# A split of row maxima into three bf16 parts: two GpSimd subtractions on upper halves, or four VectorE operations

## The chip, the core and the metric

The kernel runs on one core of a Trainium2 chip. The metric is the device time of one execution in microseconds, as the median of several runs. The core's engines run side by side, each with its own queue, and meet through semaphores: TensorE (PE; its weight loads are PEld), VectorE (DVE), ScalarE (ACT), GpSimd (POOL) and SyncE (SP), which issues all DMAs here.

## What is computed

Two transformer layers on x of 8 batches x 512 tokens x 128, in fp32, with 16 heads of 8:

```python
x = x + attn_a(layernorm(x), w1, b1, w2, b2)        # softmax attention, all keys
x = x + ffn(layernorm(x), w_gate, w_up, w_down)     # int32 weights / 127, silu(gate) * up
x = x + attn_b(layernorm(x), wq, wk, wv, wo)        # rope, causal
x = x + ffn(layernorm(x), w_gate, w_up, w_down)
```

Softmax needs the maximum of each query's scores over its keys. The kernel subtracts it inside the score product, so the maximum has to be given to TensorE in bf16, as a sum of three parts (high, mid, low) which together hold all its bits.

## The kernel before

Work is cut into 16 jobs, numbered 0 to 15: layer A's 8 batches, then layer B's. A job has 4 groups of 4 heads. A group has 4 quads: one quad is one key block of 128 for the four heads of a group. So a job has quads 0 to 15 (u in the code; g, kb = divmod(u, 4)). Some jobs run in a loop, the others are written out; every engine walks the same order (turns, body).

In quad u of a job TensorE computes, for group g, the transposed scores (scores_t, line 528, into ps_t), from which ScalarE takes the exponentials (line 668), and the product with the values (line 544, one quad behind). For the group two ahead it computes the plain scores (scores, line 515, into ps_s, two banks of a head pair each). VectorE reduces these to negated maxima (maxima, line 826, into negmax), two reductions per quad. A third kind of work is spread over the quads by tables, each step with a place (quad, half): SHIFTS, FRONT_A (normalize and project batch t + 2 of layer A), FRONT_B_IN_A and FRONT_B_IN_B (the same for layer B, with rope), TAIL_IN_A and TAIL_IN_B (output projection and feed-forward of the job before). All steps go through one PSUM bank, ps_step, so each waits until the one before has been read (step_bank).

When the last maxima of a group are there (kb = 3), VectorE splits them in split_maxima (lines 786 to 797): four operations on 128 x 16 numbers, each waiting for the one before, from negmax through negmax_rest into three column blocks of negmax_cols. In quads 1, 5, 9 and 13 TensorE transposes these columns (transpose_max, line 444; step "shift"), ScalarE copies 48 rows to shift_rows (line 647), and a DMA puts them under the queries of the group (line 347). scores_t of that group uses them from quads 4, 8, 12 and the next job's 0 on. TensorE's wait for the DMA stands at kb = 0:

```python
if kb == 0:
    pe.wait_ge(shift_loaded, 16 * (G * turn.job + g + 1))
```

VectorE's order in a quad is: maxima of pair 0, step of half 0, maxima of pair 1, at kb = 3 the split, step of half 1. Its steps in question: rest_part_a (line 771, writes qk_rest_A and frees the bank for the value projection v_A in quad 4), gate (line 810), up (line 815, frees the bank for v_B in quad 12 of layer A's jobs).

GpSimd's order by quads in layer A: 3 norm_1 of B (rstd_B line 937, centred_B line 944), then scale_attn (attn_t, line 999, waits for the reciprocals of the softmax sums to land by DMA), 4 norm_2 (line 950), 5 low_part of A (line 970), 6 norm_1 and 7 norm_2 of mid, 8 rope_1 (by_cos, by_sin), 9 rope_2, 11 rest_part_b (line 991), 14 low_part of B; copy_values (line 966) at each kb = 1. In layer B scale_attn stands in quad 5 and rope a quad later. rope_1, low_part and copy_values wait for other engines too.

## Time and profile before

| | before |
|---|---|
| median of 3 runs | 1023.75 us (1022.47 to 1028.21) |
| span of the profiled execution | 1025.9 us |
| PE busy | 932.3 us (91%) |
| DVE busy | 766.9 us (75%) |
| ACT busy | 602.1 us (59%) |
| POOL busy | 255.5 us (25%) |
| mean granted TensorE clock | 0.962 |

How its rows are read: a group row has line, engine, operation, output <- inputs, shape and count, then busy us and mean ns of one, then the engine's idle time just before and what ended it. A row of one line's or tile's view has min/median/max of the duration in ns and first and last start. A timeline row has start us, duration us, engine, line, operation; in brackets the idle time before it and what ended that. A row of the view of stretches has the stretch, its length, busy us (and instructions) of PE, PEld, DVE, ACT and POOL, then the granted clock, the share of DMA time and GB/s; its last row is the sum over all stretches asked for, and the mean.

### The profile page before, as it was taken

The numbers are of one execution on the slowest core, as the hardware profiler recorded it, in microseconds if no ns is written. First come the engines' busy times: TensorE is split into PE (matmuls) and PEld (weight loads), VectorE is DVE, ScalarE is ACT, GpSimd is POOL, SyncE is SP. The second block draws the span as 40 slices with busy tenths as digits, with TensorE's granted clock in tenths as the row PEclk, the third lists the DMA queues.
The fourth block names the chain that finished last, engine by engine and source line by source line (L and its number), as shares of the span: only waits on it lengthen the run. The fifth ranks groups of instructions, "written<-read, shape, count | busy, mean of one in ns | idle before, by whom it ended". The sixth has DMA issues, their size and how long they took to land.

```text
span 1025.9 us, 19869 instructions
## 1 busy us (share of the span) xinstructions
PE 932.3 (91%) x6208; PEld 414.5 (40%) x6208; DVE 766.9 (75%) x1281; ACT 602.1 (59%) x1290; POOL 255.5 (25%) x243
## 2 busy tenths in 40 slices
PE   2699999999988998998998999999999999999885
PEld 1223333333323333333333445555455555555432
DVE  6588878898888878888879577776767767676613
ACT  1157766667666566665666656565556555565650
POOL 3311221432523514412415125150101101020100
PEclk9579999999899899998999999999999999999997
DMA  3512121212202221221121211313121212121100
GB/s 107 157 31 71 50 55 35 56 45 65 62 24 77 51 54 42 53 65 35 35 55 46 58 46 39 81 38 90 42 60 37 63 34 66 31 72 25 45 19 23
DMA packets 44627, 54.81 MB, mean 53 GB/s; under 512 B 14368, under 2 KB 33312, under 8 KB 44576
## 3 DMA queue, kind: packets, MB, share of 16 engines
q1 hardware_dynamic: 44576, 54.16, 20.3%
q8 instruction: 28, 0.46, 0.2%
q14 instruction: 23, 0.19, 0.1%
HBM read 33.42 MB, written 15.20 MB: 47 GB/s over the span
## 4 chain that ended last, share of the span: by engine, by line
PE 55%; DVE 19%; issue 10%; DMA 6%; ACT 3%; POOL 3%; SPq 3%; DVEq 0%; POOLq 0%; ACTq 0%
PE ps_o L544 14%; PE ps_t L528 11%; PE ps_s L515 10%; DVE negmax L826 8%; PE ps_step L456 7%; PE ps_step L463 4%; DMA recip_cols<-recip 2%; DVE negmax_rest L793 2%; DVE negmax_cols L795 2%; ACT probs L668 2%; PE ps_step L435 2%; PE ps_step L429 2%; DVE negmax_cols L791 2%; PE ps_s L518 2%; PE ps_t L531 2%
## 5 line engine op out<-in xcount | busy, mean ns | idle before, releaser
L668 ACT ACTIVATE probs<-ps_t 128x512 f32<-128x512 f32 (+3 forms) x1024 | 475.2, 515 | 319.5 <-PE ps_t L528 165.7
L826 DVE TENSOR_REDUCE negmax<-ps_s 128x2 f32<-128x1024 f32 (+3 forms) x512 | 503.4, 1018 | 133.4 <-PE ps_s L518 69.8
L528 PE MATMUL ps_t<-qr,kr 99*128 99x512 bf16 (+3 forms) x1024 | 292.0, 346 | 5.3 <-ACT probs L668 2.5
L515 PE MATMUL ps_s<-kr,qr 96*128 96x512 bf16 (+3 forms) x1024 | 268.5, 350 | 25.6 <-DVE negmax L826 19.7
L544 PE MATMUL ps_o<-probs,vaug 128*32 128x512 f32 (+3 forms) x2048 | 237.6, 537 | 0.5
L528 PEld LDWEIGHTS ps_t<-qr,kr 99*128 99x128 bf16 x1024 | 89.5, 97 | 262.4 <-ACT probs L668 113.3
L515 PEld LDWEIGHTS ps_s<-kr,qr 96*128 96x128 bf16 x1024 | 97.0, 99 | 124.5 <-DVE negmax L826 43.5
L966 POOL COPY vaug<-v_all 128x128 f32 (+1 forms) x64 | 18.5, 291 | 346.9 <-PE ps_o L544 346.9
L531 PE MATMUL ps_t<-masks_b,identb 128*128 128x128 bf16 x512 | 103.1, 220 | 0.0
L518 PE MATMUL ps_s<-masks_b,identb 128*128 128x128 bf16 x512 | 98.9, 219 | 0.0
L544 PEld LDWEIGHTS ps_o<-probs,vaug 128*32 128x32 f32 x2048 | 40.6, 108 | 110.7 <-ACT probs L668 56.0
L810 DVE SCALAR_TENSOR_TENSOR gate_act<-tanh_g,ps_step 128x512 f32<-128x512 f32 x45 | 30.9, 686 | 38.9 <-ACT tanh_g L651 38.6
L518 PEld LDWEIGHTS ps_s<-masks_b,identb 128*128 128x128 bf16 x512 | 50.2, 98 | 1.3 <-issue 0.3
L456 PE MATMUL ps_step<-normed_t_mid,wu 128*128 128x512 f32 x90 | 49.1, 628 | 1.6 <-DVE gate_act L810 1.4
L531 PEld LDWEIGHTS ps_t<-masks_b,identb 128*128 128x128 bf16 x512 | 50.2, 98 | 0.7 <-issue 0.7
L456 PE MATMUL ps_step<-normed_t_mid,wg 128*128 128x512 f32 x90 | 48.9, 625 | 1.5 <-ACT shift_rows L647 1.5
L463 PE MATMUL ps_step<-wd,hidden 128*128 128x128 f32 x384 | 46.1, 277 | 2.2 <-DVE hidden L815 2.2
L463 PEld LDWEIGHTS ps_step<-wd,hidden 128*128 128x128 f32 x384 | 44.6, 192 | 3.9 <-DVE hidden L815 3.8
L801 DVE TENSOR_TENSOR x_all<-ps_step,x_all 128x512 f32 (+1 forms) x32 | 22.1, 690 | 30.8 <-PE ps_step L463 22.1
L937 POOL TENSOR_TENSOR rstd_mid<-var_eps_mid,minus_half 128x4 f32<-128x4 f32 x16 | 16.1, 1008 | 110.3 <-DVE var_eps_mid L755 110.3
L815 DVE TENSOR_TENSOR hidden<-ps_step,gate_act 128x512 f32<-128x512 f32 x45 | 30.9, 687 | 13.5 <-PE ps_step L456 13.5
L659 ACT COPY o_raw<-ps_o 128x512 f32<-128x512 f32 x64 | 37.8, 590 | 0.5 <-PE ps_o L544 0.5
(110 smaller groups left out, 755.6 us busy)
## 6 DMA issues: line engine op xcount, KB each, us to landing
parts_a<-qk_parts_A SPq DMA_DIRECT2D x16, 384.0 KB, 4.4
parts_b<-qk_parts_B SPq DMA_DIRECT2D x16, 384.0 KB, 4.4
o_cols<-o_raw SPq DMA_DIRECT2D x256, 16.0 KB
recip_cols<-recip SPq DMA_DIRECT2D x16, 256.0 KB, 3.3
qr<-parts_a SPq DMA_DIRECT2D x32, 96.0 KB
kr<-parts_a SPq DMA_DIRECT2D x32, 96.0 KB
qr<-parts_b SPq DMA_DIRECT2D x32, 96.0 KB
kr<-parts_b SPq DMA_DIRECT2D x32, 96.0 KB
```

The source lines that it names most:

```text
L456: nc.tensor.matmul(bank, w[:, 128 * hb:128 * hb + 128], normed_t["mid"][:, :], start=True, stop=True).then_inc(step_written, 1)
L463: mm = nc.tensor.matmul(ps_step[:, 128 * i:128 * i + 128], hidden[:, hb, 128 * i:128 * i + 128], wd[:, 128 * hb:128 * hb + 128], start=hb ...
L515: mm = nc.tensor.matmul(bank[:, n, 0:keys], qr[0:SH, g, j, 128 * qt:128 * qt + 128], kr[0:SH, g, j, 0:keys], start=True, stop=layer == LA)
L518: mm = nc.tensor.matmul(bank[:, n, keys - 128:keys], identb[:, :], masks_b[:, 0, :], start=False, stop=True)
L528: mm = nc.tensor.matmul(bank[:, q0:T], kr[0:KROWS, g, j, 128 * kb:128 * kb + 128], qr[0:KROWS, g, j, q0:T], start=True, stop=layer == LA)
L531: mm = nc.tensor.matmul(bank[:, q0:q0 + 128], identb[:, :], masks_b[:, 1, :], start=False, stop=True)
L544: mm = nc.tensor.matmul(ps_o[OROW * j:OROW * j + OROW, q0:T], vaug[:, g, kb, j, :], probs[:, kb % 2, j, q0:T], start=kb == 0, stop=kb == T ...
L659: nc.scalar.copy(o_raw[:, g % 2, :], ps_o[:, :]).then_inc(o_copied, 1)
L668: nc.scalar.activation(probs[:, kb % 2, j, q0:T], ps_t[j % 2][:, q0:T], ACT.Exp, scale=1.0 if layer == LA else float(DH) ** -0.5).then_inc ...
L810: nc.vector.scalar_tensor_tensor(out=gate_act[:, :], in0=tanh_g[:, :], scalar=1.0, in1=bank, op0=ALU.add, op1=ALU.mult).then_inc(step_read, 1)
L815: nc.vector.tensor_tensor(hidden[:, hb, :], bank, gate_act[:, :], ALU.mult).then_inc(step_read, 1)
L826: nc.vector.tensor_reduce(negmax[:, 2 * pair:2 * pair + 2, qt], ps_s[pair][:, :, 0:keys], AX.X, ALU.max, negate=True).then_inc(max_done, 1)
```

## The change

The maxima are written straight into one of two buffers of 128 fp32 words per partition (shift_words), by number of the group in turn. Part 0 is the maxima themselves; of each word the upper 16 bits, read in place as bf16 at a step of two, are the high part. GpSimd subtracts these from the words (part 1), and the upper halves of part 1 from part 1 (part 2). TensorE's transpose reads the upper halves of the 128 words. VectorE gets a wait for the shift rows of the group before it overwrites a buffer; TensorE waits for a count of 2 per split instead of 4. GpSimd's two subtractions stand at the end of its work for each quad with kb = 3. In the prologue the first split stands ahead of the two add_bias, the second behind them.

```diff
--- before.py
+++ after.py
@@ -177,10 +177,17 @@
         kr = sb("kr", [128, G, J, T], BF16)
         vaug = sb("vaug", [128, G, TT, J, OROW])
         probs = sb("probs", [128, 2, J, T])
-        negmax = sb("negmax", [128, J, TT])
-        negmax_rest = sb("negmax_rest", [128, J, TT])
-        negmax_cols = sb("negmax_cols", [128, 128], BF16)
-        negmax_parts = negmax_cols[:, 0:PARTS * J * TT].rearrange("p (s j q) -> p s j q", s=PARTS, j=J)
+        MAXES = J * TT
+        shift_words = sb("shift_words", [128, 2, 128])
+        shift_halves = shift_words[:, :, :].rearrange("p n c -> p (n c)").bitcast(BF16).rearrange(
+            "p (n c h) -> p n c h", n=2, h=2)
+
+        def max_part(n, part):
+            return shift_words[:, n, MAXES * part:MAXES * (part + 1)]
+
+        def upper_half(n, part):
+            return shift_halves[:, n, MAXES * part:MAXES * (part + 1), 1]
+
         shift_rows = sb("shift_rows", [PARTS * J * TT, 128], BF16)
         o_raw = sb("o_raw", [128, 2, T])
         o_cols = sb("o_cols", [128, T])
@@ -254,6 +261,7 @@
         rows_loaded = [sem(f"rows_loaded{g}") for g in range(G)]
         vaug_copied = sem("vaug_copied")
         shift_split = sem("shift_split")
+        words_zeroed = sem("words_zeroed")
         shift_loaded = sem("shift_loaded")
         o_copied = sem("o_copied")
         o_moved = [sem(f"o_moved{n}") for n in range(2)]
@@ -437,11 +445,12 @@
                                           start=True, stop=True)
                 mm.then_inc(step_written, 1)
 
-            def transpose_max(number_of_group, number):
+            def transpose_max(number_of_group, buffer, number):
 
                 step_bank(number)
-                pe.wait_ge(shift_split, 4 * (number_of_group + 1))
-                nc.tensor.transpose(ps_step_b[:, 0:128], negmax_cols[:, :], identb[:, :]).then_inc(step_written, 1)
+                pe.wait_ge(shift_split, 2 * (number_of_group + 1))
+                nc.tensor.transpose(ps_step_b[:, 0:128], shift_halves[:, buffer, :, 1],
+                                    identb[:, :]).then_inc(step_written, 1)
 
             def out_proj(turn, number):
                 step_bank(number)
@@ -498,7 +507,7 @@
                     project_hidden(wu, int(name[-1]), number)
                 elif name.startswith("shift"):
                     g = int(name[-1])
-                    transpose_max(G * turn.job + g + 1, number)
+                    transpose_max(G * turn.job + g + 1, (g + 1) % 2, number)
 
             def scores(layer, g, i, pair, number_of_group, job):
 
@@ -586,7 +595,7 @@
                     for pair in range(2):
                         scores(LA, g, qt, pair, g, 0)
                     if g == 1 and qt == 0:
-                        transpose_max(0, PROLOGUE.index("shift_first"))
+                        transpose_max(0, 0, PROLOGUE.index("shift_first"))
             pe.wait_ge(cast, CASTS)
             pe.wait_ge(loaded["rest"], 16 * REST_DMAS)
             turns(pe, body)
@@ -783,19 +792,6 @@
                     op = nc.vector.tensor_copy(dst, src)
                 op.then_inc(step_read, 1)
 
-            def split_maxima(number_of_group):
-
-                before = 4 * number_of_group
-                high, mid, low = (negmax_parts[:, n, :, :] for n in range(PARTS))
-                dve.wait_ge(max_done, 2 * TT * (number_of_group + 1))
-                nc.vector.tensor_copy(high, negmax[:, :, :]).then_inc(shift_split, 1)
-                dve.wait_ge(shift_split, before + 1)
-                nc.vector.tensor_tensor(negmax_rest[:, :, :], negmax[:, :, :], high, ALU.subtract).then_inc(shift_split, 1)
-                dve.wait_ge(shift_split, before + 2)
-                nc.vector.tensor_copy(mid, negmax_rest[:, :, :]).then_inc(shift_split, 1)
-                dve.wait_ge(shift_split, before + 3)
-                nc.vector.tensor_tensor(low, negmax_rest[:, :, :], mid, ALU.subtract).then_inc(shift_split, 1)
-
             def residual(b, number):
                 dve.wait_ge(step_written, number + 1)
                 nc.vector.tensor_tensor(x_all[:, b, :, :], ps_step[:, :].rearrange("p (i d) -> p i d", i=TT),
@@ -823,7 +819,8 @@
                 qt = query_tile(layer, i)
                 keys = last_key(layer, qt)
                 dve.wait_ge(s_ready, number + 1)
-                nc.vector.tensor_reduce(negmax[:, 2 * pair:2 * pair + 2, qt], ps_s[pair][:, :, 0:keys],
+                first = TT * 2 * pair + qt
+                nc.vector.tensor_reduce(max_part(g % 2, 0)[:, first:first + TT + 1:TT], ps_s[pair][:, :, 0:keys],
                                         AX.X, ALU.max, negate=True).then_inc(max_done, 1)
 
             def step(turn, u, half):
@@ -856,6 +853,8 @@
                     if u == 0 and turn.front_a:
                         norm_stats_1("A", turn.b_a)
                     if group:
+                        if kb == 0:
+                            dve.wait_ge(shift_loaded, 16 * (G * turn.job + g + 1))
                         maxima(group[0], group[2], kb, 0, pairs)
                     if turn.tail and turn.layer == LA and u == 6:
                         norm_stats_2("mid", turn.job)
@@ -870,8 +869,6 @@
                         reciprocals(turn.job - 1)
                     if group:
                         maxima(group[0], group[2], kb, 1, pairs + 1)
-                        if kb == TT - 1:
-                            split_maxima(G * turn.job + g + 2)
                     if turn.tail and turn.layer == LB and u == 6:
                         norm_stats_2("mid", turn.job)
                     step(turn, u, 1)
@@ -879,7 +876,7 @@
             dve.wait_ge(x_first, 16)
             norm_stats("A", 0, 1)
             finish_norm("A", 0, 1)
-            nc.vector.memset(negmax_cols[:, :].bitcast(F32), 0.0)
+            nc.vector.memset(shift_words[:, :, :], 0.0).then_inc(words_zeroed, 1)
             dve.wait_ge(loaded["ident"], 16)
             nc.vector.tensor_copy(identb[:, :], identf[:, :]).then_inc(cast, 1)
             nc.vector.memset(qr[:, :, :, :].rearrange("p g j t -> p (g j t)").bitcast(F32), 0.0).then_inc(q_zeroed, 1)
@@ -901,11 +898,11 @@
             rest_part_a(0, 1, even_bank)
             rest_part_a(1, 1, odd_bank)
             copy_v(LA, 1, 7)
+            dve.wait_ge(words_zeroed, 1)
             for g in range(2):
                 for qt in range(TT):
                     for pair in range(2):
                         maxima(LA, g, qt, pair, 2 * TT * g + 2 * qt + pair)
-                split_maxima(g)
             dve.wait_ge(x_others, 16)
             turns(dve, body)
             step(last_turn(), QUADS, 0)
@@ -990,6 +987,16 @@
                 pool.wait_ge(high_done["B"], b + 1)
                 nc.gpsimd.tensor_tensor(qk_rest["B"][:, :, :], qk_rot[:, :, :], qk_parts["B"][:, 0, :, :],
                                         ALU.subtract).then_inc(rest_done, 1)
+
+            def split_maxima(number_of_group, buffer):
+
+                before = 2 * number_of_group
+                pool.wait_ge(max_done, 2 * TT * (number_of_group + 1))
+                nc.gpsimd.tensor_tensor(max_part(buffer, 1), max_part(buffer, 0), upper_half(buffer, 0),
+                                        ALU.subtract).then_inc(shift_split, 1)
+                pool.wait_ge(shift_split, before + 1)
+                nc.gpsimd.tensor_tensor(max_part(buffer, 2), max_part(buffer, 1), upper_half(buffer, 1),
+                                        ALU.subtract).then_inc(shift_split, 1)
 
             def scale_attn(job):
 
@@ -1035,6 +1042,8 @@
                     if u == 5 and turn.front_a:
                         low_part("A", turn.b_a)
                         pool.wait_ge(step_read, turn.number("v_A") + 1)
+                    if kb == TT - 1 and turn.group_after(g, 2):
+                        split_maxima(G * turn.job + g + 2, g % 2)
 
             nc.gpsimd.memset(minus_half[:, :], -0.5).then_inc(half_filled, 1)
             pool.wait_ge(half_filled, 1)
@@ -1056,9 +1065,11 @@
                 copy_values((LA, 0, g), g)
             low_part("A", 1)
             pool.wait_ge(step_read, 8)
+            split_maxima(0, 0)
             pool.wait_ge(loaded["rest"], 16 * REST_DMAS)
             add_bias(0)
             add_bias(1)
+            split_maxima(1, 1)
             turns(pool, body)
             inverse_deviation("mid", JOBS)
```

## Rows read from the trace of the kernel before

**Rows 1.** Page: busy times, and the chain of work that ended last by line

```profile
PE 932.3 (91%) x6208; PEld 414.5 (40%) x6208; DVE 766.9 (75%) x1281; ACT 602.1 (59%) x1290; POOL 255.5 (25%) x243
...
PE ps_o L544 14%; PE ps_t L528 11%; PE ps_s L515 10%; DVE negmax L826 8%; PE ps_step L456 7%; PE ps_step L463 4%; DMA recip_cols<-recip 2%; DVE negmax_rest L793 2%; DVE negmax_cols L795 2%; ACT probs L668 2%; PE ps_step L435 2%; PE ps_step L429 2%; DVE negmax_cols L791 2%; PE ps_s L518 2%; PE ps_t L531 2%
```

**Rows 2.** Groups of VectorE's instructions, shapes kept apart: the split

```profile
L795 DVE CAST negmax_cols<-negmax_rest 128x16 bf16<-128x16 f32 x64 | 33.8, 528 | 2.2
...
L793 DVE TENSOR_TENSOR negmax_rest<-negmax,negmax_cols 128x16 f32<-128x16 f32 x64 | 27.9, 436 | 2.2
L791 DVE CAST negmax_cols<-negmax 128x16 bf16<-128x16 f32 x64 | 25.4, 397 | 2.2
...
L797 DVE TENSOR_TENSOR negmax_cols<-negmax_rest,negmax_cols 128x16 bf16<-128x16 f32 x64 | 12.8, 199 | 2.2
```

**Rows 3.** View of line 793: min/median/max of its duration

```profile
L793 DVE TENSOR_TENSOR negmax_rest<-negmax,negmax_cols x64: 174/175/2284, 47.4 to 970.6; 128x16 f32<-128x16 f32 x64
```

**Rows 4.** Timeline of VectorE, job 5, end of quad 3

```profile
401.56 1.19 DVE L793 TENSOR_TENSOR negmax_rest<-negmax,negmax_cols 128x16 f32<-128x16 f32 x1
402.78 0.96 DVE L795 CAST negmax_cols<-negmax_rest 128x16 bf16<-128x16 f32 x1
```

**Rows 5.** Timeline of GpSimd, the same stretch

```profile
401.45 1.26 POOL L999 TENSOR_TENSOR attn_t<-o_cols,recip_cols 128x512 f32<-128x512 f32 x1
402.68 1.04 POOL L950 TENSOR_TENSOR normed_B<-centred_B,rstd_B 128x512 f32<-128x512 f32 x1
```

**Rows 6.** Timeline of TensorE, job 5, quads 4 and 5

```profile
404.76 2.08 PE L435 MATMUL ps_step<-wqkv_a,normed_t_A 128*128 128x128 f32 x8 [2.48 <-DVE qk_rest_A L771]
...
409.10 0.22 PE L444 MATMUL ps_step<-identb,negmax_cols 128*128 128x128 bf16 x1
```

**Rows 7.** Stretches: job 5's quad 9; sums of quads 4, 9, 12, 5

```profile
sum 31.54, PE 21.61 PEld 9.86 DVE 28.68 ACT 12.86 POOL 13.57; mean PE 5.40 PEld 2.47 DVE 7.17 ACT 3.22 POOL 3.39
...
424.56:431.85 7.29, 5.90 (x23) 1.36 (x20) 5.72 (x6) 2.91 (x6) 2.74 (x3) 0.77 0.07 17
...
sum 36.89, PE 28.86 PEld 7.63 DVE 33.19 ACT 17.25 POOL 16.43; mean PE 4.81 PEld 1.27 DVE 5.53 ACT 2.88 POOL 2.74
...
sum 25.94, PE 20.21 PEld 9.09 DVE 25.59 ACT 10.86 POOL 10.62; mean PE 4.04 PEld 1.82 DVE 5.12 ACT 2.17 POOL 2.12
...
sum 25.17, PE 20.91 PEld 9.36 DVE 19.58 ACT 11.44 POOL 7.76; mean PE 5.23 PEld 2.34 DVE 4.89 ACT 2.86 POOL 1.94
```

**Rows 8.** Stretches: quad 4 of job 0, 9 of 1, 12 of 7, 5 of 1

```profile
73.89:77.67 3.78, 3.78 (x29) 1.83 (x25) 3.71 (x7) 3.10 (x5) 0.00 (x0) 1.00 0.34 67
144.88:149.12 4.24, 4.03 (x24) 1.23 (x20) 3.65 (x4) 2.67 (x6) 0.29 (x1) 1.00 0.01 3
573.69:577.66 3.97, 3.97 (x33) 2.15 (x29) 2.77 (x3) 2.17 (x4) 1.99 (x1) 1.00 0.24 73
129.12:133.39 4.27, 4.06 (x29) 1.88 (x26) 3.81 (x6) 2.67 (x6) 2.38 (x2) 1.00 0.03 7
```

**Rows 9.** Groups of GpSimd's instructions, shapes kept apart: the smallest

```profile
L937 POOL TENSOR_TENSOR rstd_mid<-var_eps_mid,minus_half 128x4 f32<-128x4 f32 x16 | 16.1, 1008 | 110.3 <-DVE var_eps_mid L755 110.3
...
L966 POOL COPY vaug<-v_all 128x128 f32 x36 | 10.5, 291 | 219.4 <-PE ps_o L544 219.4
```

**Rows 10.** Timelines of GpSimd and TensorE: job 6, then job 13

```profile
472.52 1.28 POOL L999 TENSOR_TENSOR attn_t<-o_cols,recip_cols 128x512 f32<-128x512 f32 x1 [0.16 <-DMA recip_cols<-recip]
...
476.02 1.04 PE L515 MATMUL ps_s<-kr,qr 96*128 96x512 bf16 x2 [1.89 <-DVE negmax L826]
...
870.74 1.06 POOL L950 TENSOR_TENSOR normed_mid<-centred_mid,rstd_mid 128x512 f32<-128x512 f32 x1
...
873.77 0.22 PE L444 MATMUL ps_step<-identb,negmax_cols 128*128 128x128 bf16 x1
```

**Rows 11.** Weight loads: line 444 (min/median/max), and a four-byte one (groups)

```profile
L444 PEld LDWEIGHTS ps_step<-identb,negmax_cols x64: 95/98/152, 48.7 to 974.4; 128*128 128x128 bf16 x64
...
L463 PEld LDWEIGHTS ps_step<-wd,hidden 128*128 128x128 f32 x384 | 44.6, 192 | 3.9 <-DVE hidden L815 3.8
```

## The prediction

> **What bounds the kernel now.** I read the page's busy times first, then the chain of work that ended last. TensorE is busy 91% of the span and VectorE 75% [rows 1], so TensorE sets the pace wherever nothing makes it wait. The chain still passes through VectorE's maxima and, with 2% each, through three of the four small operations of the split [rows 1]. That is odd for operations on 16 columns. The groups of VectorE's work explain it: the four split operations run 64 times each and have mean durations of 528, 436, 397 and 199 ns [rows 2], while the median of one is 175 ns and the longest 2284 ns [rows 3]. Their busy times sum to 33.8 + 27.9 + 25.4 + 12.8 = 99.9 us; at 175 ns each they would be 256 x 0.175 = 44.8 us. So 55 us of VectorE's busy time is something else.
>
> The timelines show what. In job 5, layer A's sixth, the subtraction that starts at 401.56 lasts 1.19 us and the cast at 402.78 lasts 0.96 us [rows 4]. On GpSimd one operation runs to 402.71 and the next to 403.72 [rows 5]. The VectorE operations end (402.75, 403.74) just when those do. A split operation that meets a running GpSimd operation is held until that one ends. The Trainium skill ("SBUF — State Buffer", section "Who interferes with whom") has it as a rule: casts in a two-port mode and operations with two SBUF inputs share a port pair with GpSimd, the second to issue fully blocks, and a VectorE reduction doesn't contend. The trace agrees as far as the ends of [rows 4] and [rows 5] go.
>
> TensorE then waits. In that job it idles 2.48 us for VectorE's qk_rest_A, which stands in VectorE's queue behind the split, and the value projection after it takes 2.08 us for eight 128x128 products [rows 6]. The clean quads below do the same work at full clock. A stall is thus paid twice: as idle time, and as a stretch at 1.2 GHz behind it. The quad 424.56 to 431.85 shows a granted clock of 0.77 [rows 7].
>
> **Stalled quads against clean ones.** A quad is the stretch between the first transposed-score products of two key blocks. I compare stalled quads with quads of nearly the same TensorE steps in other jobs, where no, or hardly any, split operation was held, or where the wait doesn't reach TensorE [rows 8]:
> - quad 4 (value projection), jobs 2 to 5: 31.54 us in four [rows 7], clean 3.78 [rows 8]; excess 31.54 - 15.12 = 16.4 us
> - quad 9 (shift, up), jobs 2 to 7: 36.89 in six, clean 4.24; excess 36.89 - 25.44 = 11.5
> - quad 12 (value projection of B), jobs 2 to 6: 25.94 in five, clean 3.97; excess 25.94 - 19.85 = 6.1
> - quad 5 (shift, output projection), jobs 2, 3, 6, 7: 25.17 in four, clean 4.27; excess 25.17 - 17.08 = 8.1
>
> Together 42.1 us. In jobs 0 and 1, VectorE bounds a quad each right behind a split of 4 x 0.2 = 0.8 us with its gaps, and quad 4 of job 1 is stalled a little: 2 us more. Layer B's jobs (from 591 us) have no quad that waits long behind a split; its split operations stand beside TensorE work. I put nothing there.
>
> **The change part by part.**
> Four VectorE operations per group go away, 256 in all. What they free on VectorE is 99.9 us, of which 44 us lies on the path (the excess above) and the rest is hidden by TensorE, which is the bound in the clean quads.
>
> Two GpSimd subtractions per group come in, 128 in all. No row shows a 16-column subtraction there. The nearest are a copy of 128 columns at 291 ns and a power on 4 columns at 1008 ns [rows 9]. I take 0.25 us each, near the copy, since a subtraction is plain work like it; with the hand-over 0.6 us a split. The ends are 0.1 and 1.0 us, so a split lasts 0.2 to 2.1 us. The Trainium skill ("GPSIMD Engine Reference", section "Engine selection") speaks against the move: elementwise work belongs on VectorE, GpSimd being about 2x slower with two inputs. By it, twice 175 ns, a split would be 0.7 us; no row here shows the pair, and the sum would stay the same, since what follows is about slack.
>
> The split is off the path while it ends before TensorE's transpose of the maxima, two quads later. It now starts after the maxima and after what is queued ahead of it on GpSimd. The tight places are these. In jobs 2 to 5 (job 5 stands for them) GpSimd is through attn_t at 402.71 [rows 5]; TensorE transposes at 409.10 [rows 6], and without the stall about 3.9 us earlier, at 405.2: 2.5 us of slack. In jobs 6 and 7, attn_t waits for a DMA and ends at 473.80 (job 6); the scores ahead of the transpose start at 476.02 behind 1.89 us of idle time [rows 10], so at 474.13 without it, and the transpose some 0.5 us later (half of their 1.04 at the lower clock): 0.8 us of slack. In layer B's quads 7 (job 13 stands for them), normed_mid ends at 871.80 and the transpose is at 873.77 [rows 10]: 1.97 us. At 0.6 us per split all hold. At 2.1 us jobs 6 and 7 lose 1.3 us each and layer B 0.1 to 0.6 in eight jobs: 5 us. So this costs 0, at most 5.
>
> Behind the split on GpSimd stand normed_B, the rope products, copies of values and the next normalization. Each slips by at most a split or to the end of the maxima (by_cos in quad 8 by some 1.5 us); their readers come a quad or more later, the high part of B three quads later. Cost 0, and about 0.5 us a job if that cover is gone.
>
> VectorE's new wait for the shift rows before the first maxima of a group is met already: TensorE waits for the same count before the scores that these maxima read. Cost 0 (up to 0.05 us of issue, 64 times, 3 us). In exchange four waits a group go.
>
> The transpose reads bf16 at every second place. Its weight load takes 98 ns; a load of four-byte weights takes 192 ns [rows 11]. Were the spaced load as slow and nothing beside it, 64 x 0.094 = 6 us; loads run beside matmuls, so I take 0. In the prologue the added biases move behind the first split; nothing waits for them soon. A gain from any of these I exclude: each adds work or a place in a queue.
>
> **Sum.** 1025.9 - 42.1 - 2 = 981.8 us of span. The median of the runs, 1023.75, is 2.15 us under the profiled span, so 979.7; I say 980. Bounds of the unknown costs: up to 5 + 3 + 6 = 14 us, so to 994; and 4 us below for excess that I left out in layer B and at the job borders, 976. Taking the excess itself as uncertain by 15% (6 us) widens this to 970 to 995.
>
> **Rivals.**
> (a) Another wait takes the place of part of it. In layer A's quad 3 the split stands behind attn_t, which waits for the reciprocals' DMA. If that lands relatively later once the job is shorter, TensorE waits at every shift of quad 5 instead, say 1.5 us and as much again at the lower clock, in 8 jobs: 8 x 3 = 24 us given back, 1004. For it: in jobs 6 and 7 it lands last [rows 10]. Against: the quads before it don't get shorter, and in jobs 2 to 5 attn_t didn't wait.
> (b) The stalls have a second cause, such as ScalarE's copies, that comes due just behind. Then only VectorE's two bounded quads and half of quad 4's and 9's excess go: 2 + 14 = 16, 1008. Against: the clean quads have the same ScalarE steps.
> (c) Slower. GpSimd's small subtractions are dear, spaced reads above all. At 2.1 us a split the cost is 5 us; each us beyond this falls on quads 5 and 9 in 15 jobs, some 30 us with little of it hidden. From 2.1 + 39/30 = 3.4 us a split on (1.7 us an operation) the change loses. At 3 us an operation, 6 us a split, the cost is 5 + 3.9 x 30 = 122 us against 44 gained: about 1100. For it: the power takes 1.0 us on 4 columns. Against: it is the only such row, and a copy with 8 times the columns takes 0.29.
> (d) It doesn't do what it says: GpSimd's split is held by VectorE in turn, as the first rule above would allow. Behind the maxima VectorE has reductions and operations on PSUM, which were never held. This would end as (a).
>
> **How the numbers follow.** Forecast (970 to 995): 0.76. (a) and (d), 995 to 1010: 0.12. (b), 1003 to 1018: 0.05. Gain beyond 970: 0.03. (c): 0.04. Of (b) and of (c) 0.01 each lands within 0.5% of before. The range 968 to 1002 holds the forecast and half of (a), about 0.84. A measurement of this kernel can tell about 0.5% (5 us) from no change. Faster by over 0.5%: 0.95; within: 0.02; slower: 0.03.
>
> **What the profile after would show.** VectorE busy near 667 us, GpSimd near 288, a granted clock of 1.0 in layer A. Jobs 2 to 5 at about 63 us each instead of 70 to 72. Quads 4, 9, 12 near 4 us. If (a): waits of the transpose (line of transpose_max) or of what follows it for GpSimd. If (c): subtractions over 1 us each. The forecast is wrong if TensorE still idles for VectorE in those quads with no split there.

## The result and the profile after

The changed kernel takes 982.73 us (median of 4 runs, 980.47 to 983.68) against 1023.11 before (4 runs); the ratio is 0.9591, with a 95% interval of 0.9558 to 0.9623. The prediction was 980, with a range of 968 to 1002.

The page of the changed kernel, busy times and the chain that ended last by line; they answer to [rows 1]:

```profile
PE 916.4 (93%) x6208; PEld 413.3 (42%) x6208; DVE 670.9 (68%) x1025; ACT 600.3 (61%) x1290; POOL 281.6 (29%) x371
...
PE ps_o L553 17%; PE ps_t L537 15%; PE ps_s L524 12%; PE ps_step L465 8%; PE ps_step L472 4%; DMA recip_cols<-recip 3%; PE ps_step L437 3%; DVE shift_words L823 3%; ACT probs L677 2%; PE ps_s L527 2%; DMA recip<-recips 2%; PE ps_t L540 2%; PE ps_step L432 2%; PE ps_step L443 1%; POOL attn_t L1006 1%
```

VectorE is 96 us less busy, GpSimd 26 us more. VectorE's share of the chain has fallen from the maxima's 8% and some 6% for the split to 3%. The span is 981.1 us, with a mean granted clock of 0.975.

GpSimd's groups by line and form: the split as it is now (mean in ns behind the busy time), which answers to [rows 2]:

```profile
L998 POOL TENSOR_TENSOR shift_words<-shift_words 128x16 f32<-128x16 f32 x64 | 13.9, 217 | 5.0
L995 POOL TENSOR_TENSOR shift_words<-shift_words 128x16 f32<-128x16 f32 x64 | 13.8, 216 | 242.2 <-DVE shift_words L823 242.2
```

GpSimd's timeline in job 5, end of quad 3, with its neighbours (answers to [rows 5]):

```profile
375.83 1.27 POOL L1006 TENSOR_TENSOR attn_t<-o_cols,recip_cols 128x512 f32<-128x512 f32 x1
377.06 0.22 POOL L995 TENSOR_TENSOR shift_words<-shift_words 128x16 f32<-128x16 f32 x1
377.36 0.22 POOL L998 TENSOR_TENSOR shift_words<-shift_words 128x16 f32<-128x16 f32 x1
```

And TensorE's a few us later (answers to [rows 6]): the value projection, and the transpose of the maxima.

```profile
376.49 1.05 PE L443 MATMUL ps_step<-wqkv_a,normed_t_A 128*128 128x128 f32 x8
...
379.35 0.22 PE L452 MATMUL ps_step<-identb,shift_words 128*128 128x128 bf16 x1
```

The idle time of 2.48 us ahead of the projection is gone, and it takes 1.05 us where it took 2.08. GpSimd is through the split at 377.58; the transpose comes at 379.35, so 1.8 us of slack are left.

The sums over the same stretches as in [rows 7], in the same order: quad 4 of jobs 2 to 5, quad 9 of 2 to 7, quad 12 of 2 to 6, quad 5 of 2, 3, 6 and 7:

```profile
sum 15.11, PE 15.11 PEld 7.41 DVE 14.28 ACT 12.41 POOL 14.80; mean PE 3.78 PEld 1.85 DVE 3.57 ACT 3.10 POOL 3.70
...
sum 25.40, PE 24.13 PEld 7.61 DVE 21.36 ACT 16.05 POOL 21.69; mean PE 4.02 PEld 1.27 DVE 3.56 ACT 2.68 POOL 3.61
...
sum 18.90, PE 18.90 PEld 9.23 DVE 14.86 ACT 10.86 POOL 12.59; mean PE 3.78 PEld 1.85 DVE 2.97 ACT 2.17 POOL 2.52
...
sum 17.25, PE 16.01 PEld 7.47 DVE 14.10 ACT 10.93 POOL 9.86; mean PE 4.00 PEld 1.87 DVE 3.52 ACT 2.73 POOL 2.46
```

They fell by 31.54 - 15.11 = 16.4, 36.89 - 25.40 = 11.5, 25.94 - 18.90 = 7.0 and 25.17 - 17.25 = 7.9 us. That is 42.9 in all (from the unrounded sums), of the 44.8 by which the span fell. Nearly all of the gain is thus in 19 quads of six jobs.

### The profile page after: what moved, and what is told of

Its sections match the earlier page's. It is cut to its first block, busy times and chain, and to the rows that moved or that the text cites. A ratio compares the mean times of both kernels' runs of the same rounds, so it can differ in the third digit from the quotient of the medians.

```text
span 981.1 us, 19733 instructions
## 1 busy us (share of the span) xinstructions
PE 916.4 (93%) x6208; PEld 413.3 (42%) x6208; DVE 670.9 (68%) x1025; ACT 600.3 (61%) x1290; POOL 281.6 (29%) x371
## 4 chain that ended last, share of the span: by engine, by line
PE 67%; issue 9%; DMA 7%; DVE 6%; ACT 4%; POOL 3%; SPq 3%; ACTq 0%; POOLq 0%; DVEq 0%
PE ps_o L553 17%; PE ps_t L537 15%; PE ps_s L524 12%; PE ps_step L465 8%; PE ps_step L472 4%; DMA recip_cols<-recip 3%; PE ps_step L437 3%; DVE shift_words L823 3%; ACT probs L677 2%; PE ps_s L527 2%; DMA recip<-recips 2%; PE ps_t L540 2%; PE ps_step L432 2%; PE ps_step L443 1%; POOL attn_t L1006 1%
## 5 line engine op out<-in xcount | busy, mean ns | idle before, releaser
L823 DVE TENSOR_REDUCE shift_words<-ps_s 128x2 f32<-128x1024 f32 (+3 forms) x512 | 504.7, 1019 | 173.1 <-PE ps_s L527 92.4
L524 PE MATMUL ps_s<-kr,qr 96*128 96x512 bf16 (+3 forms) x1024 | 265.3, 348 | 11.2 <-DVE shift_words L823 6.3
L553 PE MATMUL ps_o<-probs,vaug 128*32 128x512 f32 (+3 forms) x2048 | 232.1, 526 | 0.5
L995 POOL TENSOR_TENSOR shift_words<-shift_words 128x16 f32<-128x16 f32 x64 | 13.8, 216 | 242.2 <-DVE shift_words L823 242.2
L527 PEld LDWEIGHTS ps_s<-masks_b,identb 128*128 128x128 bf16 x512 | 50.1, 98 | 1.4 <-issue 0.3
```

The lines of the kernel that those rows point to most:

```text
L524: mm = nc.tensor.matmul(bank[:, n, 0:keys], qr[0:SH, g, j, 128 * qt:128 * qt + 128], kr[0:SH, g, j, 0:keys], start=True, stop=layer == LA)
L527: mm = nc.tensor.matmul(bank[:, n, keys - 128:keys], identb[:, :], masks_b[:, 0, :], start=False, stop=True)
L553: mm = nc.tensor.matmul(ps_o[OROW * j:OROW * j + OROW, q0:T], vaug[:, g, kb, j, :], probs[:, kb % 2, j, q0:T], start=kb == 0, stop=kb == T ...
L823: nc.vector.tensor_reduce(max_part(g % 2, 0)[:, first:first + TT + 1:TT], ps_s[pair][:, :, 0:keys], AX.X, ALU.max, negate=True).then_inc(m ...
```

## The experiments

Three theories stood open after the result. H: the loss before was the time for which GpSimd's running operations held VectorE's split. W: it was VectorE's own work of 0.8 us per group. P: it came from the buffers or the shorter chain of the new split. Each table entry below is a sum over the same quads as above, in us, from views of stretches:

| kernel | median, us | ratio to before | quad 4 x4 | quad 9 x6 | quad 12 x5 | quad 5 x4 |
|---|---|---|---|---|---|---|
| before | 1023.11 | 1 | 31.5 | 36.9 | 25.9 | 25.2 |
| changed | 982.73 | 0.959 | 15.1 | 25.4 | 18.9 | 17.3 |
| held | 1007.79 | 0.980 | 29.2 | 26.3 | 26.0 | 19.0 |
| free | 984.27 | 0.958 | 15.7 | 25.4 | 18.9 | 17.2 |
| pool_waits | 984.57 | 0.957 | 15.8 | 25.4 | 18.9 | 17.1 |
| dve_halves | 993.66 | 0.967 | 20.9 | 31.0 | 18.9 | 17.1 |
| delays | 1015.48 | 0.989 | 32.7 | 30.4 | 24.1 | 27.7 |
| pool_plus1 | 982.18 | 0.958 | 15.1 | 25.4 | 18.9 | 18.5 |
| pool_plus3 | 1026.98 | 1.002 | 15.1 | 25.4 | 18.9 | 27.3 |
| split_first | 981.93 | 0.957 | 15.1 | 25.4 | 18.9 | 17.1 |

The ratios are against runs of the kernel before on the same chip, whose medians were 1023 to 1028 us; their intervals are about 0.003 to either side (0.005 for delays). The quads are those of one profiled execution of each kernel.

**held: the old VectorE operations put back beside the new split.**

```diff
                         maxima(group[0], group[2], kb, 1, pairs + 1)
+                        if kb == TT - 1:
+                            old_operations(G * turn.job + g + 2, g % 2)
...
+                first, rest = max_part(buffer, 0), old_rest[:, :]
+                nc.vector.tensor_copy(old_cols[:, 0, :], first).then_inc(old_split, 1)
+                dve.wait_ge(old_split, before + 1)
+                nc.vector.tensor_tensor(rest, first, old_cols[:, 0, :], ALU.subtract).then_inc(old_split, 1)
+                dve.wait_ge(old_split, before + 2)
+                nc.vector.tensor_copy(old_cols[:, 1, :], rest).then_inc(old_split, 1)
+                dve.wait_ge(old_split, before + 3)
+                nc.vector.tensor_tensor(old_fill[:, :], rest, old_cols[:, 1, :], ALU.subtract).then_inc(old_split, 1)
```

> The changed kernel, with the four VectorE operations of the old split put back where they stood, on the same maxima and with the same waits; their results go to scratch tiles that nobody reads. GpSimd's split stays the one that is used. Theory H (what the old split cost is that GpSimd's running operations held it; the held time reached TensorE): the holds come back, quads 4 and 9 of jobs 2 to 5 are long again (31 and 37 us in the sums of 4 and 6 quads), and the time is 1017 to 1028. Theory W (it is VectorE's own 0.8 us per group that counted): the same time here, but then the kernel `free` is as slow as this one. Theory P (the gain came from elsewhere, from the buffers or the shorter chain): 983 to 990.

Measured: 1007.79 us, 25 us above the changed kernel, but short of the 1017 to 1028 that H gave. Quad 12 is as long as before and quad 4 nearly so (29.2 instead of 31.5). Quad 9 isn't (26.3 instead of 36.9), nor is quad 5 (19.0 instead of 25.2). For quad 9 the timelines of VectorE and of GpSimd in job 5 behind quad 7 show why:

```profile
410.70 0.17 DVE L804 CAST old_cols<-shift_words 128x16 bf16<-128x16 f32 x1
410.91 0.17 DVE L806 TENSOR_TENSOR old_rest<-shift_words,old_cols 128x16 f32<-128x16 f32 x1
411.12 0.17 DVE L808 CAST old_cols<-old_rest 128x16 bf16<-128x16 f32 x1
411.33 2.26 DVE L810 TENSOR_TENSOR old_fill<-old_rest,old_cols 128x16 f32<-128x16 f32 x1
```

```profile
411.21 2.35 POOL L994 TENSOR_TENSOR by_cos<-qk_raw,cosines 128x1024 f32<-128x1024 f32 x1
413.52 2.36 POOL L996 TENSOR_TENSOR by_sin<-qk_raw,sines 128x1024 f32<-128x1024 f32 x1
```

The rope products stand behind GpSimd's own split now, which waits for the same maxima. So by_cos starts 0.5 us behind the maxima instead of ahead of them. Only the last of the four operations is held: it ends at 413.59, and by_cos at 413.56. Before, the first two of the four were held, for 1.36 and 2.28 us in this job. The four end 2.9 us behind the maxima instead of 4.1, and quad 9 has slack for nearly all of that. The expectation had overlooked that the new place of the split moves GpSimd's later work too.

**free: as many operations, of a kind that isn't held.**

```diff
...
+                tiles = [max_part(buffer, 0), old_rest[:, :], old_fill[:, :], old_rest[:, :], old_fill[:, :]]
+                for n in range(4):
+                    if n:
+                        dve.wait_ge(old_split, before + n)
+                    nc.vector.tensor_reduce(tiles[n + 1], tiles[n].unsqueeze(2), AX.X, ALU.max).then_inc(old_split, 1)
```

> The changed kernel with four VectorE operations of about the same length at the same place and with the same waits, but reductions over an axis of one, 16 numbers each, to scratch tiles. They read one tile and GpSimd has, as the reductions of the maxima show, no hold on them. Theory H: 0.7 to 1.0 us a group without holds, which the clean quads hide: 983 to 988, durations with no outliers. Theory W: 1010 to 1025, as `held`.

Measured: 984.27 us. One of VectorE's groups:

```profile
L807 DVE TENSOR_REDUCE old_fill<-old_rest 128x16 f32<-128x16 f32 x128 | 21.7, 170 | 4.4
```

The mean is 170 ns, and the longest of all 256 reductions took 171 ns, so none was held, at the same place and in the same number. Many began while GpSimd was in the middle of an operation, such as those behind quad 3 beside centred_B. VectorE's own 0.8 us a group costs 0.15 us in each quad 4 (15.7 against 15.1) and 0.8 us in job 1 (62.6 against 61.8). `held`, in which only the kind of operation differs (and with it the scratch tiles), takes 23.5 us more. W has fallen: VectorE does the old number of operations here, and the time is the changed kernel's within the measurement (ratios 0.958 and 0.959). P isn't tested by this run, which keeps the new split and its buffers. Against P stand `held`, which keeps them too and loses 25 us, and the next run, which has neither.

**pool_waits: the kernel before, with GpSimd made to wait.**

```diff
                     if kb == 1 and group:
                         copy_values(group, first + g + 3)
+                    if turn.layer == LA and turn.tail and u in (3, 8, 11):
+                        pool.wait_ge(shift_split, 4 * (G * turn.job + (0 if u == 3 else 1 if u == 8 else 2) + 3))
```

> The kernel before, its VectorE split untouched; in layer A's jobs from 1 on GpSimd waits for the group's split to be done before its work of quads 3, 8 and 11 (so no long GpSimd operation runs beside a split there). Theory H: the split takes 0.8 us again in quads 3, 7 and 11, and most of the gain is had without moving anything: 983 to 992. Theory W: 1020 or more, since VectorE does all it did and GpSimd is later. The rest of the difference to the changed kernel, if any, should stand in quad 5 of jobs 6 and 7, where attn_t ends a microsecond later.

Measured: 984.57 us. VectorE's split is the old one, the buffers are the old ones, and the whole gain is there within the measurement (ratio 0.9573, 0.954 to 0.9605, against 0.9591, 0.9558 to 0.9623). So P has fallen too. Its groups answer to [rows 2]:

```profile
L795 DVE CAST negmax_cols<-negmax_rest 128x16 bf16<-128x16 f32 x64 | 19.0, 297 | 2.4 <-DVE negmax_rest L793 0.2
L791 DVE CAST negmax_cols<-negmax 128x16 bf16<-128x16 f32 x64 | 12.5, 196 | 2.2
L793 DVE TENSOR_TENSOR negmax_rest<-negmax,negmax_cols 128x16 f32<-128x16 f32 x64 | 11.2, 175 | 2.2
L797 DVE TENSOR_TENSOR negmax_cols<-negmax_rest,negmax_cols 128x16 bf16<-128x16 f32 x64 | 11.2, 175 | 2.2
```

Both subtractions are at their 175 ns in all 64 groups (the longest took 177). The casts are still held in layer B, where no wait was added, and its jobs are as long as before (54.1, 52.9 and 50.4 us against 54.0, 52.9 and 50.1). In job 5's quad 3 GpSimd starts 2.1 us later against the maxima than before, and quad 5 is no longer for it; the expected rest of a difference in quad 5 of jobs 6 and 7 isn't there.

**dve_halves: the new split, on VectorE.** The two subtractions of the change with nc.vector and dve in the place of nc.gpsimd and pool, called behind the last maxima as the old split was:

```diff
                         maxima(group[0], group[2], kb, 1, pairs + 1)
+                        if kb == TT - 1:
+                            split_maxima(G * turn.job + g + 2, g % 2)
...
-                    if kb == TT - 1 and turn.group_after(g, 2):
-                        split_maxima(G * turn.job + g + 2, g % 2)
```

> The changed kernel with its two subtractions on the upper halves on VectorE instead of GpSimd, in the old split's place. Half of the operations, the same buffers. Theory H: what counts is whether GpSimd is in the middle of something. Quad 7's split still meets by_cos and by_sin, so quad 9 stays at about 37 us in six; quad 11's ends before qk_rest_B holds it, so quad 12 is clean (19 to 20 in five); quad 4 loses 1 to 1.5 us a job. In all 983 + 11.5 + 5 = 999 (992 to 1006). Theory W: half of the work, so half of each excess: quad 9 31 us, quad 12 22 us, 1003 in all.

Measured: 993.66 us, inside H's range and a little less than its 999. Quad 12 is clean (18.9), as H has it and W doesn't (22). Quad 4 loses 5.8 / 4 = 1.5 us a job, as expected. But quad 9 is 31.0: that is W's number, not H's 37. The timelines of VectorE and of GpSimd behind quad 7 of job 5 show that it is still a hold:

```profile
400.02 1.37 DVE L799 TENSOR_TENSOR shift_words<-shift_words 128x16 f32<-128x16 f32 x1
401.43 2.29 DVE L802 TENSOR_TENSOR shift_words<-shift_words 128x16 f32<-128x16 f32 x1
```

```profile
398.99 2.37 POOL L987 TENSOR_TENSOR by_cos<-qk_raw,cosines 128x1024 f32<-128x1024 f32 x1 [0.72 <-ACT qk_raw L646]
401.31 2.37 POOL L989 TENSOR_TENSOR by_sin<-qk_raw,sines 128x1024 f32<-128x1024 f32 x1
```

Both operations are held to the ends of GpSimd's two (401.39 and 403.72 against 401.36 and 403.68), as the first two of four were before; what is saved is only the two behind them, 0.4 us. A quad 9 takes 5.2 us: 0.4 less than the 5.66 of before's jobs 2 and 3. The rest of the difference, some 3.3 us, is the clock: two of before's six quads 9 had a stretch at 1.2 GHz and 7.3 us ([rows 7] has one), none has it here. H's 37 had taken over before's length whole, the two unheld operations and the clock with it. That quad 9 comes to half of its excess, as W says, is chance by this account; `free` is what refutes W.

**delays: late by as much, with nothing held.** Reductions of 1.2 us (1215 ns in the mean) in the old split's place:

```diff
+                        if turn.layer == LA and turn.front_b:
+                            for n in {3: (0, 1, 2), 7: (3, 4, 5), 11: (6, 7)}.get(u, ()):
+                                dve.wait_ge(late_done, 8 * (turn.job - 2) + n + 1)
+                                nc.vector.tensor_reduce(late_out[:, :], late_in[:, :, :], AX.X,
+                                                        ALU.max).then_inc(late_done, 1)
```

> The changed kernel with reductions of 128x1024 zeros (about 1.2 us each, never held, result unused) on VectorE in the old split's place: three in quad 3, three in quad 7, two in quad 11, in jobs 2 to 7 of layer A only. So VectorE is late by about as much as the held splits made it (3.4, 4.1 and 2.75 us), with no hold anywhere. Theory L (TensorE loses what VectorE is late beyond a fixed slack: 0.7 us ahead of quad 4, 2.7 ahead of quad 9, 1.3 ahead of quad 12, and a stretch at the lower clock where the idle time is about 2.5 us): quad 4 about 3.0 idle and 1.4 clock, quad 9 about 1.0, quad 12 about 1.2, some 37 us in all, 1020 (1012 to 1026). Rival G (the loss before came from GpSimd's side, its operations being slowed or later too): 983 to 995.

Measured: 1015.48 us, with four runs from 1011.59 to 1024.07, of which the profiled one is the longest. The excess of the four kinds of quads over the changed kernel's is 17.6 + 5.0 + 5.2 + 10.5 = 38.3 us in that execution. The 37 expected were for a run of 1020, so the agreement is partly luck. VectorE's lateness alone thus makes 33 of the 42 us of the loss by the medians, with no operation held. The rival on GpSimd's side (G, 983 to 995) isn't needed and is refuted as the main cause. The copy isn't exact (quad 9 has 30.4 us and not 36.9, quad 5 has 27.7 and not 25.2), so that some of the last 9 us came from elsewhere isn't excluded. Two stretches of quads 4, of jobs 2 and 3 (stretch and length, busy us of PE, PEld, DVE, ACT and POOL, then the granted clock):

```profile
187.35:195.78 8.43, 5.83 (x28) 2.67 (x24) 7.38 (x8) 3.21 (x5) 3.78 (x6) 0.73 0.16 39
257.74:265.68 7.94, 5.34 (x29) 2.19 (x25) 7.29 (x8) 3.22 (x5) 3.78 (x6) 0.82 0.18 41
```

The work is the same, TensorE waits 2.60 us for qk_rest_A in both, and the clock isn't the same. The spread of the four runs goes with the clock too: their mean granted clocks were 0.958, 0.964, 0.973 and 0.971 at 1024.07, 1018.98, 1011.59 and 1011.99 us.

The same quad in two kernels prices the clock. TensorE's value projection in job 5, first in the kernel with the split by halves on VectorE, then in the one with the old operations put back:

```profile
385.83 1.16 PE L443 MATMUL ps_step<-wqkv_a,normed_t_A 128*128 128x128 f32 x8 [1.19 <-DVE qk_rest_A L780]
```

```profile
394.92 2.08 PE L447 MATMUL ps_step<-wqkv_a,normed_t_A 128*128 128x128 f32 x8 [1.69 <-DVE qk_rest_A L784]
```

Idle for 1.19 us, TensorE went on at full clock and the quad took 5.23 us. Idle for 1.69 us it went on at the lower level, and the quad took 7.33. Half a microsecond more of waiting cost 2.1 us, and it did so in all four jobs of each kernel (5.2 us against 7.2 to 7.3). The idle time alone doesn't decide it, though. In the kernel before, TensorE has the same two waits in quad 9 of jobs 3 and 5, of 0.50 and 0.83 us. Yet job 3's quad ran at full clock, and took 5.66 us where job 5's took 7.29 at a granted clock of 0.77 [rows 7]:

```profile
282.37:288.03 5.66, 4.27 (x24) 1.19 (x20) 5.63 (x6) 2.91 (x6) 2.73 (x3) 1.00 0.05 14
```

What else decides it stays open.

**pool_plus1 and pool_plus3: GpSimd's split made dearer.** One or three operations of 128x512 ahead of the two subtractions (written here for both, n is 1 or 3):

```diff
                 pool.wait_ge(max_done, 2 * TT * (number_of_group + 1))
+                for k in range(n):
+                    pool.wait_ge(idle_done, n * number_of_group + k + 1)
+                    nc.gpsimd.tensor_tensor(idle_out[:, :], idle_in[:, :], idle_in[:, :],
+                                            ALU.subtract).then_inc(idle_done, 1)
```

> The changed kernel with one operation of 128x512 (1.27 us, unused result) on GpSimd ahead of the two subtractions of every split, so a split takes 1.9 us instead of 0.5 to 0.6. The slack in the prediction: 2.5 us in jobs 2 to 5, 0.8 in jobs 6 and 7 (used up, as the profile after shows waits of 0.3 and 0.5 us there), 1.97 in layer B's quads 7. So 1.3 us each in jobs 6 and 7 and next to nothing in layer B: 984 to 989. Rival (c) as a steeper slope, no slack at all: 64 x 1.3 = 80 us more, 1060. Rival that GpSimd at 30% never matters: 983.

> As pool_plus1 with three such operations, so a split takes 4.4 us. The prediction's slope for dear GpSimd operations (5 us at 2.1 us a split, then 30 us for each further us) gives 5 + 2.3 x 30 = 74 us, 1057. From the slacks one by one: 1.9 us in jobs 2 to 5, 3.8 in 6 and 7, 1.2 in layer B's quads 5 and 2.4 in its quads 9, eight jobs each: 7.6 + 7.6 + 9.6 + 19 = 44 us, and up to half as much again at the lower clock: 1027 to 1050. Hidden entirely: 983 to 990.

The added operations were cheaper than the expectations took them to be. They took 1.04 us each and not attn_t's 1.27; the group in the run with three:

```profile
L1000 POOL TENSOR_TENSOR idle_out<-idle_in 128x512 f32<-128x512 f32 x192 | 199.9, 1041 | 246.1 <-DVE shift_words L826 206.3
```

So a split lasted 1.5 us with one and 3.75 us with three, instead of 1.9 and 4.4.

Measured: 982.18 us with one, no difference to the changed kernel and 2 us below the 984 to 989 expected. With three it is 1026.98, which is before's time (ratio 1.0021, 0.9995 to 1.0048). With one, the quads 5 of jobs 6 and 7 grew by 0.8 and 0.5 us (18.5 against 17.3 in the sum), near the 0.7 each by which 1.5 us exceed the slack of 0.8. The transpose's waits for GpSimd are 2.1 us in the whole run. With three there are 28 such waits in the view of waits (total, number, longest), and a stretch of layer B shows that one can cost more than its length:

```profile
PE ps_step L455 <- POOL shift_words L1005: 37.7, 28, 2.9
```

```profile
807.34:814.67 7.33, 5.69 (x31) 1.89 (x28) 2.69 (x4) 3.42 (x8) 2.73 (x5) 0.77 0.09 25
```

The stretch is quad 9 of job 12, which takes 4.02 us in the changed kernel. In jobs 10, 11, 13 and 14 the same wait of 1.64 us left the clock at 1.00, and the quad took 5.7.

At 3.75 us a split, the slacks one by one give 4 x 1.25 + 2 x 3.15 + 8 x 0.55 + 8 x 1.75 = 30 us, and 45 with half as much again at the lower clock: 1013 to 1028. The measured 1027 lies at the upper end. The prediction's slope (5 us, then 30 for each us beyond 2.1) gives 5 + 1.65 x 30 = 54 us for it, 1037, which is 10 too many. That the measured time meets the low end of the 1027 to 1050 expected is luck, since these were worked out for 4.4 us. The price has a step: 1.0 us more per split cost nothing, 3.2 us more cost 44 us.

**split_first: the split of quad 3 ahead of the wait for the reciprocals.**

```diff
+                    if u == 3 and turn.group_after(g, 2):
+                        split_maxima(G * turn.job + g + 2, g % 2)
                     if turn.tail:
                         if u == (5 if late else 3):
                             scale_attn(turn.job - 1)
...
-                    if kb == TT - 1 and turn.group_after(g, 2):
+                    if kb == TT - 1 and u > 3 and turn.group_after(g, 2):
```

> The changed kernel with GpSimd's split of quad 3 ahead of scale_attn, which waits for a DMA. The transpose's waits for GpSimd in quad 5 of jobs 6 and 7 (0.3 and 0.5 us) go away, and attn_t comes 0.5 us later in the jobs where it was the one queued: 982 to 983.5, no difference that can be measured. Were rival (a) of the prediction at work in more jobs than the profile shows: 975 to 980.

Measured: 981.93 us; the waits of the transpose in jobs 6 and 7 are gone (quad 5: 17.1 against 17.3), and the time is the same within the measurement. It is the safer order, not a faster one.

## Why the prediction was right

**What bounds the kernel.** Right: the split's long operations were holds by GpSimd, and `free` and `pool_waits` show both halves of it: the same number of operations unheld leaves the gain as it is, and keeping GpSimd away from them gives all of it. By the Trainium skill ("SBUF — State Buffer", section "Who interferes with whom"), casts in a two-port mode and VectorE operations with two inputs in SBUF contend with GpSimd, and reductions never do. The runs agree wherever GpSimd ran an operation of 128x512 or 128x1024: subtractions and casts that began in the middle of it ended within 0.04 us of its end, reductions at the same place were never held (171 ns at most).

One sentence of the prediction was too wide: that a split operation that meets a running GpSimd operation is held. Beside the power on 4 columns (line 937) none was. Job 13 of the kernel before, rows of both engines:

```profile
868.64 1.01 POOL L937 TENSOR_TENSOR rstd_mid<-var_eps_mid,minus_half 128x4 f32<-128x4 f32 x1 [4.28 <-DVE var_eps_mid L755]
869.30 0.17 DVE L791 CAST negmax_cols<-negmax 128x16 bf16<-128x16 f32 x1
869.62 1.04 POOL L944 TENSOR_TENSOR centred_mid<-x_all,meanvar_mid 128x512 f32<-128x512 f32 x1
869.72 0.97 DVE L795 CAST negmax_cols<-negmax_rest 128x16 bf16<-128x16 f32 x1
```

The first cast begins 0.66 us into the power, which runs 0.18 us beyond the cast's end, and takes its usual 0.17. The second meets centred_mid and is held. Eight casts of the kernel before, and eight subtractions with two inputs in `dve_halves`, ran beside the power unheld, by GpSimd's rows; all began 0.6 to 0.7 us into it, so its first half isn't tested. The Trainium skill's section has the engine that issues first keep the shared ports for the whole instruction. These rows don't show that for the power, and the measurement decides. It changed nothing in the sum, since all of these stand in layer B, where the prediction put nothing.

**The excess of the stalled quads.** Forecast 16.4 + 11.5 + 6.1 + 8.1 = 42.1 us, measured 16.4 + 11.5 + 7.0 + 7.9 = 42.9. The term that was off most is quad 12, by 0.9 us. Its clean quad was job 7's, 3.97 us [rows 8]; in jobs 2 to 6 the changed kernel takes 3.78. Job 7's quad scores the first groups of layer B, whose masks TensorE adds in products of their own (x33 instead of x29), so it was a slightly longer quad and not the same one.

**The rest of the path.** Forecast 2 us in jobs 0 and 1. The jobs went from 53.4 and 63.2 to 53.0 and 61.8 us: 1.8.

**GpSimd's new work.** 0.25 us an operation was taken and 0.217 measured; a split takes 0.52 us with the hand-over. Busy times of 667 and 288 us were forecast for VectorE and GpSimd, and 670.9 and 281.6 came. The advice of the Trainium skill ("GPSIMD Engine Reference", section "Engine selection") to keep elementwise work on VectorE holds for the operation, but not by the factor of about 2 that it gives for two inputs: it took 217 ns against 175, 1.24 times as long, at this size of 16 columns. It didn't matter for the kernel.

**The slacks.** That of jobs 2 to 5 was put at 2.5 us before the split's own 0.6, and 1.8 were left after. Jobs 6 and 7 had 0.8 us by the prediction, and TensorE in fact waited 0.3 and 0.5 us there for GpSimd: in job 6 attn_t waited 0.62 us for the reciprocals' DMA, where it had been 0.16 [rows 10]. That is rival (a), with waits of 0.8 us, of which 0.2 show in the quads' lengths (17.25 against 17.06 in `split_first`), in the place of 24. One more wait for attn_t stands in job 8, where the output projection waits for attn_t; TensorE's timeline:

```profile
565.61 1.13 PE L459 MATMUL ps_step<-wout_a,attn_t 128*128 128x128 f32 x8 [1.74 <-POOL attn_t L1006]
```

That job is 0.8 us longer than before (54.8 against 54.0), the only one longer by more than 0.1. It takes 53.5 to 54.4 us in the experiments, but for 55.9 in `pool_plus3`, and the wait ends with the reciprocals' DMA; I put it down to when that lands, which no run tested.

**The transpose of spaced halves.** Taken at 0: its weight load has a median of 98 ns after as before [rows 11], and the product one of 218.

**From the span to the time.** This step was off by some 4 us, and hardly showed. The profiled execution of the changed kernel took 982.84 us at a span of 981.1, so 1.7 us lie around the span. The prediction subtracted 2.15 us from before's span to come to its median. With 1.7 us around it, before's profiled execution would have taken about 1027.6 (an estimate), well above the median of 1023: one of the long ones. So the span fell by 44.8 us (44.1 forecast) and the median by 40.4. The forecast of 979.7 would have been 981.8 + 1.7 = 983.5 for that execution, against 982.84 measured.

**The range.** Its bounds don't follow from the prediction's own terms: 980 + 14 + 6 is 1000, not 995. The result lies so near the forecast that nothing hung on it.

**The rivals.** (b), a second cause behind the stalls, is refuted: no quad of the four kinds kept any excess, but for the 0.2 us of job 7's quad 5, which is GpSimd's. (c), dear subtractions, had the right shape, and its break-even at 3.4 us a split (1.7 us an operation) was a little early: `pool_plus3`, at 3.75 us, is where gain and loss are equal. Its slope let every split lose alike, while the slacks are of very different sizes. (d), GpSimd held by VectorE, doesn't show: 216 and 217 ns in the mean, and the longest of the 128 subtractions took 221.

## What to carry to other kernels

Where the mean of a small VectorE operation lies far above its median, suspect a hold and look at what GpSimd finishes when it ends. Then either take GpSimd's wide operations out of its way with a wait, or move the operation. The first gave 4.3% here for two lines, the second 4.1%, which is no difference. Reductions weren't held, but no run here computes the split with them. Put the price on the path, from quads or stages that do the same work without the wait, and from the slack of each place: a delay within the slack is free, and one beyond it can cost more than its own length, because of the clock.

## What the runs showed that was not expected

A stall of TensorE can cost far more than its length, and not in proportion. With 1.19 us of idle time quad 4 took 1.45 us more than the clean one, with 1.69 us it took 3.55 more, at a granted clock of 0.77. Equal stalls of 2.60 us ended at 0.73 or 0.82 from job to job, and equal ones in quad 9 at 1.00 or 0.77.

The runs of the changed kernel lie closer together: 980.5 to 983.7 us in 4 runs, against 1019.5 to 1029.6 in the 24 of the kernel before. In `delays`, at least, the spread went with the granted clock.

An added wait, or an operation in GpSimd's queue, moves what is behind it. In `held` this alone left one held operation in quad 7 where there had been two, and took 10 us off the loss in quad 9.

Not every GpSimd operation holds VectorE: the power on 4 columns takes 1.0 us and held nothing, while operations of 128x512 of the same length did.
